# Two recurrent layers on one core: one count per pair of steps, the outer loop's jump between the projections, state matmuls in blocks over two buffers

## The edit

- Every semaphore gets one per half or per part, counted so that layer 0's step and layer 1's step of a pair wait for the same number. VectorE computes one register value for a pair of steps, where it computed four; TensorE waits for n + 1.
- On TensorE the loop over chunks now runs project(1), the steps, project(0) of the next chunk; the first project(0) of the loop moves ahead of it. The jump back lies between project(0) and project(1). The inner loop counts steps between two registers.
- Within a step, the matmuls go in blocks of 4 (one block of 128 output features by one half of the state). The first half of the sums is complete after 20 of the 32 matmuls, where it was after 24; the second half of the state is waited for after 12 matmuls, where it was after 8. The states alternate between two buffers.
- GpSimd copies layer 0's chunk of x to a place of fixed address, adds into another fixed place, and copies the sum back to X. Its two waits ahead of the low part become one.

```diff
-        h_wide = per_layer(sb, "h_wide_", [P, M, NW], fp16)
-        h_part = [h[:, :, 0:S * B].rearrange("p m (s b) -> p m s b", s=S) for h in h_wide]
+        x_next = sb("x_next", [P, M, U, B], fp32)
+        x_sum = sb("x_sum", [P, M, U, B], fp32)
+        h_wide = [[sb(f"h_wide_{l}_{odd}", [P, M, NW], fp16) for odd in range(2)] for l in L]
+        h_part = [[h[:, :, 0:S * B].rearrange("p m (s b) -> p m s b", s=S) for h in hs] for hs in h_wide]
...
-            def add_states(l, c, part):
+            def fetch_x1(c):
+                wait_apart(h_used[0][-1], used(0, c - 1, len(PARTS) - 1))
+                nc.gpsimd.tensor_copy(x_next[:, :, :, :], chunk(c)).then_inc(x1_next, 1)
+                pool.wait_ge(x1_next, c + 1)
+            def split_x1(c, part):
                 now = PARTS[part]
-                nc.gpsimd.tensor_tensor(chunk(c)[:, :, now, :], chunk(c)[:, :, now, :], h_chunk[l][:, :, now, :],
-                                        ALU.add).then_inc(h_used[l], 1)
-            def split_x1(c, part):
+                parts_done = c * len(PARTS) + (part + 1)
+                pool.wait_ge(tanh_done[0][-1], steps_done(c, now.stop - 1))
+                nc.gpsimd.tensor_tensor(x_part[1][:, :, now, HI, :], x_next[:, :, now, :], h_chunk[0][:, :, now, :],
+                                        ALU.add).then_inc(x1_sums, 1)
+                nc.gpsimd.tensor_tensor(x_sum[:, :, now, :], x_next[:, :, now, :], h_chunk[0][:, :, now, :],
+                                        ALU.add).then_inc(x1_sums, 1)
+                pool.wait_ge(x1_sums, 2 * parts_done)
+                nc.gpsimd.tensor_tensor(x_part[1][:, :, now, LO, :], x_sum[:, :, now, :], x_part[1][:, :, now, HI, :],
+                                        ALU.subtract).then_inc(x_ready[1], now.stop - now.start)
+                nc.gpsimd.tensor_copy(chunk(c)[:, :, now, :], x_sum[:, :, now, :]).then_inc(h_used[0][part], U)
+            def add_states(c, part):
                 now = PARTS[part]
-                wait_apart(tanh_done[0], c * (H * U) + H * now.stop)
-                nc.gpsimd.tensor_tensor(x_part[1][:, :, now, HI, :], chunk(c)[:, :, now, :], h_chunk[0][:, :, now, :],
-                                        ALU.add).then_inc(x_hi[1], 1)
-                add_states(0, c, part)
-                wait_apart(h_used[0], used(c, part))
-                wait_apart(x_hi[1], c * len(PARTS) + part + 1)
-                nc.gpsimd.tensor_tensor(x_part[1][:, :, now, LO, :], chunk(c)[:, :, now, :], x_part[1][:, :, now, HI, :],
-                                        ALU.subtract).then_inc(x_ready, 1)
+                wait_apart(tanh_done[1][-1], steps_done(c + 1, now.stop - 1))
+                wait_apart(h_used[0][part], used(0, c, part))
+                nc.gpsimd.tensor_tensor(chunk(c)[:, :, now, :], chunk(c)[:, :, now, :], h_chunk[1][:, :, now, :],
+                                        ALU.add).then_inc(h_used[1][part], U)
...
                 if layer0:
                     if not isinstance(c, int) or c >= 1:
                         wait_apart(proj_done[1], c)
+                    fetch_x1(c)
                     for part in range(len(PARTS)):
                         split_x1(c, part)
                 if layer1:
-                    for part, now in enumerate(PARTS):
-                        wait_apart(tanh_done[1], (c - 1) * (H * U) + H * now.stop)
-                        add_states(1, c - 1, part)
+                    for part in range(len(PARTS)):
+                        add_states(c - 1, part)
...
-            def step(l, c, u):
+            def step(l, turn, u):
                 for part, now in enumerate(PARTS):
                     if u == now.start:
-                        act.wait_ge(h_used[l], used(c - 1, part))
+                        act.wait_ge(h_used[l][part], steps_done(turn, u))
                 for h in range(H):
-                    act.wait_ge(sum_ready[l], halves(c, u, h))
-                    nc.scalar.activation(h_part[l][:, half(h), HI, :], z_sum[l][:, half(h), :], ACT.Tanh,
+                    act.wait_ge(sum_ready[l][h], steps_done(turn, u))
+                    nc.scalar.activation(h_part[l][(u + 1) % 2][:, half(h), HI, :], z_sum[l][:, half(h), :], ACT.Tanh,
                                          scale=1.0 / WSCALE)
                     nc.scalar.activation(h_chunk[l][:, half(h), u, :], z_sum[l][:, half(h), :], ACT.Tanh,
-                                         scale=1.0 / WSCALE).then_inc(tanh_done[l], 1)
+                                         scale=1.0 / WSCALE).then_inc(tanh_done[l][h], 1)
...
-            registers = [[dve.alloc_register(f"due_{n}_{h}") for h in range(H)] for n in range(2)]
-            def counts(n, c, u):
-                values = [halves(c, u, h) for h in range(H)]
-                if isinstance(c, int):
-                    return values
-                for register, value in zip(registers[n % 2], values):
-                    dve.reg_mov(register, value)
-                return [dve.snap(register) for register in registers[n % 2]]
-            def steps(order, behind=None):
-                order = list(order)
-                due = counts(0, *order[0][1:])
-                for n, (l, c, u) in enumerate(order):
+            registers = [dve.alloc_register(f"due_{n}") for n in range(2)]
+            def count(turn, u):
+                if isinstance(turn, int):
+                    return steps_done(turn, u)
+                dve.reg_mov(registers[u % 2], steps_done(turn, u))
+                return dve.snap(registers[u % 2])
+            def steps(layers, turn, behind=None):
+                due = count(turn, 0)
+                for u in range(U):
                     now = due
-                    for h in range(H):
-                        dve.wait_ge(z_ready[l], now[h])
-                        nc.vector.tensor_reduce(z_sum[l][:, half(h), :], z_terms(l, h, u), AX.XY,
-                                                ALU.add).then_inc(sum_ready[l], 1)
-                    if n + 1 < len(order):
-                        due = counts(n + 1, *order[n + 1][1:])
-                    for h in range(H):
-                        dve.wait_ge(tanh_done[l], now[h])
-                        nc.vector.tensor_tensor(h_part[l][:, half(h), LO, :], h_chunk[l][:, half(h), u, :],
-                                                h_part[l][:, half(h), HI, :],
-                                                ALU.subtract).then_inc(h_ready[l], 1)
+                    for l in layers:
+                        for h in range(H):
+                            dve.wait_ge(z_ready[l][h], now)
+                            nc.vector.tensor_reduce(z_sum[l][:, half(h), :], z_terms(l, h, u), AX.XY,
+                                                    ALU.add).then_inc(sum_ready[l][h], 1)
+                        if l == layers[-1] and u + 1 < U:
+                            due = count(turn, u + 1)
+                        made = h_part[l][(u + 1) % 2]
+                        for h in range(H):
+                            dve.wait_ge(tanh_done[l][h], now)
+                            nc.vector.tensor_tensor(made[:, half(h), LO, :], h_chunk[l][:, half(h), u, :],
+                                                    made[:, half(h), HI, :],
+                                                    ALU.subtract).then_inc(h_ready[l][h], 1)
                     if behind:
                         behind(u)
-            steps(((0, 0, u) for u in range(U)), behind=split_layer1)
+            steps((0,), 0, behind=split_layer1)
             with dve.Fori(1, C) as c:
-                steps((l, c - l, u) for u in range(U) for l in L)
-            steps((1, C - 1, u) for u in range(U))
+                steps(L, c)
...
-            def step(l, t):
-                for hk in range(H):
-                    for h in range(H):
-                        if hk == 0:
-                            pe.wait_ge(h_ready[l], t * H + h + 1)
-                        for m in range(MH):
-                            at = z_bank(l, h) + m * GROUP
-                            for k in range(hk * MH, (hk + 1) * MH):
-                                for w in range(S):
-                                    last = nc.tensor.matmul(
-                                        banks[:, at:at + NW],
-                                        w_part["h", l][:, k, w, (h * MH + m) * P:(h * MH + m + 1) * P],
-                                        h_wide[l][:, k, :], start=(hk, m, k, w) == (0, 0, 0, 0),
-                                        stop=(hk, m, k, w) == (H - 1, MH - 1, M - 1, S - 1), skip_group_check=True)
-                        if hk == H - 1:
-                            last.then_inc(z_ready[l], 1)
+            def step(l, n, odd):
+                def multiply(hk, *blocks):
+                    for m in blocks:
+                        at = z_bank(l, m // MH) + m % MH * GROUP
+                        for k in range(hk * MH, (hk + 1) * MH):
```

(123 more changed lines are left out.)

3 lines of the change are left out of this document (1 added, 2 removed).

## The computation

```python
def layer(x, h0, Wx, Wh, b):
    xw = jnp.swapaxes(jnp.einsum('ntd,dh->nth', x, Wx) + b, 0, 1)
    def step(prev_h, xw_t):
        next_h = jnp.tanh(prev_h @ Wh + xw_t)
        return (next_h, next_h)
    _, hs = jax.lax.scan(step, h0, xw)
    return jnp.swapaxes(hs, 0, 1)

x = x + layer(x, cond, L0_Wx, L0_Wh, L0_b)
x = x + layer(x, cond, L1_Wx, L1_Wh, L1_b)
```

## The kernel as it stood

| what | value |
|---|---|
| measured time, median (lowest to highest) | 3653.77 us (3653.19 to 3654.57) |
| profiled execution, its own time | 3659.29 us |
| its span | 3657.4 us |
| PE (TensorE matmul) busy | 3590.6 us, 98% |
| DVE (VectorE) busy | 2392.5 us, 65% |
| ACT (ScalarE) busy | 2028.1 us, 55% |
| POOL (GpSimd) busy | 596.4 us, 16% |
| state matmuls (L405), count and busy | 131072, 3333.6 us |
| projection matmuls (L387), count and busy | 8192, 269.6 us |
| PE idle just before the bias matmul that opens a projection (L381) | 42.8 us, of it "issue" 31.8 us |
| PE idle just before state matmuls (L405) | 21.1 us, of it waiting for DVE's h_wide 17.7 us |

### One profiled run, no edit

One profiled execution on the slowest core, in us unless ns is written; L12 is line 12 of the kernel. 1 busy time (PEld: TensorE's weight loads), 2 busy tenths in 40 slices (PEclk: granted clock), 3 DMA queues, 4 the chain that ended last, 5 costly groups with the idle time before them and its releaser, 6 DMA issues.

```text
span 3657.4 us, 343708 instructions
## 1 busy us (share of the span) xinstructions
PE 3590.6 (98%) x139520; PEld 3566.1 (98%) x139520; DVE 2392.5 (65%) x16422; ACT 2028.1 (55%) x16401; POOL 596.4 (16%) x2318
## 2 busy tenths in 40 slices
PE   7999999999999999999999999999999999999998
PEld 7999999999999999999999999999999999999998
DVE  6666666666666666666666666666666666666665
ACT  4555555555555555555555555555555555555554
POOL 1111111111111111111111111111111111111111
PEclk8999999999999999999999999999999999999998
DMA  3000000000000000000000000000000000000000
GB/s 140 0 0 0 0 0 0 0 0 0 23 0 0 0 0 0 0 0 0 0 23 0 0 0 0 0 0 0 0 0 23 0 0 0 0 11 0 6 3 4
DMA packets 3972, 21.26 MB, mean 6 GB/s; under 512 B 472, under 2 KB 1008, under 8 KB 3312
## 3 DMA queue, kind: packets, MB, share of 16 engines
q1 hardware_dynamic: 3952, 20.99, 1.4%
HBM read 12.60 MB, written 8.39 MB: 6 GB/s over the span
## 4 chain that ended last, share of the span: by engine, by line
PE 97%; issue 1%; DVE 1%; ACT 1%; DMA 0%; POOL 0%; SPq 0%; POOLq 0%; ACTq 0%
PE banks L405 90%; PE banks L387 7%; PE banks L381 1%; ACT h_wide L274 0%; ACT h_chunk L276 0%; DVE h_wide L365 0%; DVE z_sum L358 0%; DMA w_f_x<-wx 0%; DVE w_part_h L318 0%; DVE w_part_x L318 0%; POOL x_part L208 0%; DVE b_tmp L306 0%; DVE b_rest L311 0%; DVE b_part L309 0%; ACT w_part_x L261 0%
## 5 line engine op out<-in xcount | busy, mean ns | idle before, releaser
L405 PE MATMUL banks<-h_wide,w_part_h 128*128 128x32 f16 x131072 | 3333.6, 176 | 21.1 <-DVE h_wide L365 17.7
L405 PEld LDWEIGHTS banks<-h_wide,w_part_h 128*128 128x128 f16 x131072 | 3311.9, 96 | 33.1 <-DVE h_wide L365 21.1
L274 ACT ACTIVATE h_wide<-z_sum 128x4 f16<-128x4 f32 x8192 | 1623.3, 198 | 1622.9 <-DVE z_sum L358 1621.6
L365 DVE TENSOR_TENSOR h_wide<-h_chunk,h_wide 128x4 f16<-128x4 f32 x8192 | 1346.7, 164 | 938.1 <-ACT h_chunk L276 828.7
L358 DVE TENSOR_REDUCE z_sum<-banks 128x4 f32<-128x16 f32 x8192 | 1354.7, 172 | 320.0 <-PE banks L405 307.7
L276 ACT ACTIVATE h_chunk<-z_sum 128x4 f32<-128x4 f32 x8192 | 1553.1, 190 | 0.0
L208 POOL TENSOR_TENSOR x_part<-X,h_chunk 128x32 f16<-128x32 f32 x512 | 130.3, 254 | 2776.8 <-ACT h_chunk L276 2776.8
L387 PE MATMUL banks<-x_part,w_part_x 128*128 128x64 f16 x8192 | 269.6, 194 | 0.0
L201 POOL TENSOR_TENSOR X<-X,h_chunk 128x32 f32 (+1 forms) x1024 | 258.1, 252 | 40.0 <-ACT h_chunk L276 25.5
L387 PEld LDWEIGHTS banks<-x_part,w_part_x 128*128 128x128 f16 x8192 | 261.0, 98 | 0.0
L213 POOL TENSOR_TENSOR x_part<-X,x_part 128x32 f16<-128x32 f16 (+1 forms) x512 | 129.5, 253 | 173.3 <-POOL X L201 173.1
(11 more groups left out here) (14 smaller groups left out, 5.5 us busy)
## 6 DMA issues: line engine op xcount, KB each, us to landing
X<-x_t SPq DMA_DIRECT2D x1, 8064.0 KB, 27.8
out_t<-X SPq DMA_DIRECT2D x3, 2048.0 KB, 7.6
w_f_x<-wx SPq DMA_DIRECT2D x4, 512.0 KB, 4.4
w_f_h<-wh SPq DMA_DIRECT2D x4, 512.0 KB, 5.7
out_t<-X SPq DMA_DIRECT2D x1, 1024.0 KB, 4.4
out_t<-X SPq DMA_DIRECT2D x1, 512.0 KB, 2.8
out_t<-X SPq DMA_DIRECT2D x1, 256.0 KB, 2.0
X<-x_t SPq DMA_DIRECT2D x1, 128.0 KB, 4.2
```

What stands on the lines that cost most here:

```text
L274: nc.scalar.activation(h_part[l][:, half(h), HI, :], z_sum[l][:, half(h), :], ACT.Tanh, scale=1.0 / WSCALE)
L365: nc.vector.tensor_tensor(h_part[l][:, half(h), LO, :], h_chunk[l][:, half(h), u, :], h_part[l][:, half(h), HI, :], ALU.subtract).then_inc ...
L405: last = nc.tensor.matmul(banks[:, at:at + NW], w_part["h", l][:, k, w, (h * MH + m) * P:(h * MH + m + 1) * P], h_wide[l][:, k, :], start= ...
```

## Expected

TensorE was taken to bound the kernel. 127 chunks x (0.27 us at the jump + 0.05 us of small stalls) = 41 us, plus 3 us in the lone steps: 3654 - 44 = 3610 us, range 3585 to 3643 us.

## Timing with the edit

Run time stayed within half a per cent, up by 0.4%.

| what | value |
|---|---|
| before, median | 3654.17 us (3653.19 to 3655.78) |
| after, median | 3668.67 us (3667.73 to 3669.85) |
| ratio | 1.004, 95% interval 1.0027 to 1.0052 |
| profiled execution after, its own time / its span | 3667.91 / 3665.8 us |
| PE busy | 3633.4 us, 99% |

The change made the kernel 14.5 us slower, where 44 us faster was forecast. The profiled execution of the kernel before was 5 us longer than its median and that of the changed kernel was not, so the two traces are only 8.4 us apart in their spans.

The account below looks back on a forecast made before the run.

Parts of the forecast that it names:

- The pause at the jump: TensorE, ahead of a chunk's first projection: jump moved between the projections is partly hidden, 0.2 to 0.35 us back per chunk.
- Fewer register values bring TensorE nothing: TensorE's register work: computing fewer register values was expected to bring no gain that the forecast could see.
- Small stalls would partly go, thanks to four matmuls of slack: TensorE's state matmuls: at most 0.12 us of stalls per chunk, partly removed by 0.10 us extra slack; 0.05 us summed.
- The lone steps: The 32 one-layer steps, 1.62 us each: first half ready four matmuls earlier gives 0.10 us each, 3 us.
- whether it holds the second projection up: GpSimd's last low part, ending 2019.62 before the second projection at 2019.80, limits the gain; shorter waits move it some 0.2 us forward.
- The forecast's way to the other side: Jump costs its full 0.42 us between projections, inner loop's exit pauses 0.1 us, nothing hidden: 3667 us; slower by over 0.2%: 0.07.

## Review

### Why the kernel became slower, and where the forecast went wrong

**The main cause.** At the beginning of each part of 4 time steps, ScalarE's tanh waits for two things: VectorE's sums, which come last, and GpSimd's use of the old states, long met. The change gave both waits the same count. Until then, a register operation for the second count stood between them and carried the early wait. Now both came to the tanh, one of them had to go into a semaphore instruction ahead of it, and it was the late one. The tanh starts 0.26 us after the reduce, and not 0.20, at 8 places in each chunk, and TensorE's pauses outside the jumps grew from 129 to 610 ns in a chunk: 481 ns, as much as 8 x 0.06 us. Sending the early wait ahead in an instruction of its own, and changing nothing else, brought them to 244 ns, took the chunk from 28.309 to 27.922 us (127 x 0.387 = 49 us), and the kernel from 1.0040 of the old one's time to 0.9886. Putting the late wait ahead in the otherwise unchanged old kernel cost 80 us.

**The pause at the jump: right.** The forecast expected 0.2 to 0.35 us per chunk back from moving the outer jump between the two projections. The pause ahead of the first projection fell from 409 to 22 ns, the distance between the projections grew by 80 ns, so 0.31 us came back; with the jump put back in its old place the chunk was 0.231 us longer. The projection's matmuls do cover most of the jump. The Trainium skill says in "Runtime: NRT & Kernel Launch", section "Instruction fetch mechanics", that a taken branch whose target isn't in the two pages of instructions held at the time forces a fetch before execution goes on. The traces show a pause that depends on what stands ahead of the jump; what the pause consists of, no run here shows.

**Fewer register values bring TensorE nothing: probably wrong at the inner jump, where it helped.** The pause at the inner loop's jump fell from 118 to 27 ns. It was 42 ns with the old order of the outer loop and 46 ns with the old order of the blocks, so neither of these gave most of it. The fewer register values are the likely reason; they weren't tried alone. Outside the jumps the step held: state matmuls follow each other at 25.0 ns in both kernels.

**Small stalls would partly go, thanks to four matmuls of slack: this is the step that failed.** The forecast took at most 0.12 us per chunk for stalls of that kind, and 0.05 us as won. What the runs showed instead is 0.48 us per chunk of them more, and 0.37 us of that went when the delay of the tanh alone was taken away; a delay on ScalarE stood nowhere in the sum. Three things were missed.

First, it didn't ask what the shared count does to the waits on ScalarE, though the old kernel's last 16 steps, where the counts are constants, already had the later tanh at each part's beginning (0.27 us after the reduce, and not 0.21).

Secondly, the tanh has no room. The page before seems to show some:

```profile
L274 ACT ACTIVATE h_wide<-z_sum 128x4 f16<-128x4 f32 x8192 | 1623.3, 198 | 1622.9 <-DVE z_sum L358 1621.6
```

But this idle time is part of a closed round. VectorE takes its instructions in order, and from one layer's reduce through ScalarE's tanhs and VectorE's own two subtractions to the other layer's reduce is 0.805 us by the exact starts, a little more than TensorE's 32 matmuls at 25.0 ns, 0.800 us. In the kernel before, TensorE runs the 2nd to the 7th layer step of a chunk without a pause, while the reduces already stand 0.805 us apart; from then on up to the inner jump, and again in the last nine steps, it pauses by some 6 ns a step in the mean, 111 of the 129 ns. So most of the old small pauses were this difference, and a delay in the round comes through as soon as the lead that a projection or a jump gives is used up: at five of the eight places TensorE waits 47 to 52 ns ahead of the step and some 10 ns more inside it, of the 60.

Thirdly, slack from the new order of the blocks can't shorten that round: a half that is ready earlier is taken up only after the other layer's subtractions. With the old order of the blocks, and ScalarE's wait sent ahead, the kernel took 3623.7 us against 3619.8. The 0.12 us itself was misread, too. It came from comparing the first 447 state matmuls with all 1024, and the inner jump lies between them: 118 ns.

**The lone steps: right in size, somewhat less in all.** Of 32 steps with one layer, 0.10 us each was expected. In the last 16 steps of the kernel, TensorE's steps start 1.51 us apart in the middle, where it was 1.62:

```profile
3660.26 1.03 PE L414 MATMUL banks<-h_wide,w_part_h 128*128 128x32 f16 x32 [0.48 <-DVE h_wide L377]
3661.77 1.03 PE L414 MATMUL banks<-h_wide,w_part_h 128*128 128x32 f16 x32 [0.48 <-DVE h_wide L377]
```

Both lone stretches together are 2.1 us shorter in the traces, where 3 us was expected. Against that stands something the forecast did not count: the loop now ends with a projection for a chunk that doesn't exist. The pages show it, 8224 projection matmuls where it was 8192, and it takes 1.0 us.

**GpSimd: the forecast looked only at whether it holds the second projection up.** It doesn't: its last low part ends at 2023.22 where the second projection starts at 2023.43. But its operations on 128x128 elements come later against the chunk's first steps (the longest of them starts 1.12 us after the first state matmul, where it was 0.74), and there is one more of them. In the old kernel it ended 0.14 us before VectorE's first subtractions of a chunk (2021.99 and 2022.13). Now some 250 of VectorE's 8192 subtractions fall beside these operations and take over 0.2 us and not 0.164 us; in the old kernel 2 do. What that costs is at most about what is left with ScalarE's wait sent ahead: 244 ns of other pauses against the old 129, some 15 us, of it 46 + 31 ns ahead of the 3rd and 4th layer steps. Reading X where the chunk lies, without the copy, didn't win it: the kernel took 3639.4 us (0.9949 of the old one, against 0.9886 with the copy), because new collisions came at the ends of the parts.

**The sum.** The forecast gained 41 us at the chunks and 3 us in the lone steps. With ScalarE's wait repaired the ratio to the old kernel was 0.9886, which is 42 us of 3654. That this agrees is in part luck: a chunk got 0.32 us back at the outer jump (0.27 was in the sum) and 0.09 at the inner one (nothing was), and lost 0.115 us by more small pauses, where 0.05 us of gain was in it. One delay that wasn't in the sum, some 50 us, turned the sign. The forecast's way to the other side ended at 3667 us, close to the measured 3668.7, but by another mechanism: it had the jump cost its full length between the projections, and there it cost 0.08 us.

### What to carry to other kernels

A change of counters is a change of instructions: look, for each wait that comes last on a chain, whether it is still held by the instruction that needs it, and send the early waits ahead in an instruction of their own. Before granting a chain slack, add up its engine's whole round in program order, the other streams' work included, and compare it with the bounding engine's step (here 0.805 us against 0.800); an engine that is busy 56% of the time can still be on the path. And when a neighbour stage gets shorter, look what now runs beside it.

### What the runs showed of the hardware

- A wait ahead of an activation in an instruction of its own starts 0.199 us after the reduce that it waits for, as the activation itself would, and the activation follows 0.062 us later. With the early wait in an instruction of its own, and the late one on the activation, the activation starts 0.20 us after the reduce, as without the second wait.
- The two input buffers of VectorE's subtraction lie in SBUF. It took 0.164 us alone, and in the places where GpSimd's operations on 128x128 elements ran it took 0.27 us in the mean in the changed kernel, and 0.32 us, up to 0.363, with ScalarE's wait sent ahead. The Trainium skill says in "SBUF — State Buffer", section "SBUF: two separate sides", that a VectorE operation with two SBUF inputs and a GpSimd operation that reads SBUF lock each other out for a whole instruction. The long ones agree with that. Some 1500 subtractions that overlap GpSimd's 128x32 operations in the same traces, by the starts and lengths shown, took 0.164 us all the same, and in some 500 of them the GpSimd operation had started first, some 0.15 us earlier; these don't fit. In the run without the copy, the 503 new long ones at the parts' ends are nearly all such that GpSimd's subtraction had started some 0.05 us earlier. What decides isn't settled by these runs.
- State matmuls of 32 columns, each with weights of its own, follow each other at 25.0 ns; the projection's, of 64 columns, at 29.
